# Paced loads, fewer waits and a reordered norm tail in a row-scan and linear-attention kernel

## The edit

- The sync engine's loads of the second to fourth weights, of the last rows of x and of all constants no longer are issued at once, but each after a given row of scan 0. x comes in four pieces in place of three.
- GpSimd and VectorE drop waits that others imply in each step. The wait for GpSimd's rest moves from VectorE to TensorE, ahead of the low products.
- In the last step of scans 1 and 3 the high products come behind the low products of the step before, with no filling product. At the turn from scan 1 to scan 2 VectorE makes the halves that the first row of image 2 needs first, and ScalarE copies the folded projection.
- Token-major turns start at step 20 of scan 3, not 16.
- In both norms the statistics of all runs but the last ones are merged by one `bn_aggr` ahead of the member product (GpSimd multiplies the variance by the count), so that member product and last `bn_aggr` are smaller: 60 columns for 216 and 36 for 96. The member product in the middle of scan 3 goes.
- The shift is made by GpSimd. The first scale and the high weights of the queries are made by ScalarE, the high weights of the keys straight from the root on VectorE.
- The key sums `sums` are kept in PSUM, not SBUF.

```diff
--- before.py
+++ after.py
@@ -54,6 +54,8 @@
 MEMBERS = 4
 STAT_RUNS = NCH // 2 + 1
+LAST_RUNS = (2, 1)
+MERGED_COUNT = (CHUNK // 2 * (STAT_RUNS - 2), CHUNK * (GROUPS_OF - 1))
...
+MERGED_AT = STEPS - 5
 FILL = 128
+TURNED_AFTER = 2 * SLAB + SLAB // 2
...
@@ -210,13 +217,14 @@
         proj_ps = bank[0:4] + [bank[6], bank[5]]
         fold_ps, gather_ps, small_ps = bank[7], bank[4], bank[5]
         bias_ps = bank[4:6]
+        sums_ps = bank[7][:, 0:HEADS]
         den_ps = bank[6:8] + bank[2:4]
         back_ps = bank[4:6]
         stats_ps = bank[6]
         z_ps = bank[0:4]
         rows_of = slice(0, C), slice(C, P)
-        x_loaded = [sem(f"x_loaded{n}") for n in range(3)]
+        x_loaded = [sem(f"x_loaded{n}") for n in range(4)]
         w_loaded = [sem(f"w_loaded{k}") for k in range(SCANS)]
...
@@ -253,7 +263,7 @@
         fin_ready = [sem(f"fin_ready{n}") for n in range(len(STORES))]
-        X_PIECES = (CH, 4 * CH, H)
...
@@ -337,6 +347,13 @@
             return (n // 2, slice(W - CH * (n + 1), W - CH * (n - 1))) if n < NCH - 2 else \
                 (STAT_RUNS - NCH + n, slice(W - CH * (n + 1), W - CH * n))
+        def stats_of_run(n, run):
+            runs = (STAT_RUNS, GROUPS_OF)[n] - LAST_RUNS[n]
+            if run < runs:
+                return (stats1, stats2)[n][:, run, :]
...
@@ -348,13 +365,22 @@
         @block.sync
         def _(sp):
             sp.dma_start(wts[:, 0], conv_w[0]).then_inc(w_loaded[0], 16)
-            for n, end in enumerate(X_PIECES[1:], 1):
-                first = X_PIECES[n - 1]
-                sp.dma_start(images[0][:, first:end, :], x[:, first:end, :]).then_inc(x_loaded[n], 16)
-            for k in range(1, SCANS):
-                sp.dma_start(wts[:, k], conv_w[k]).then_inc(w_loaded[k], 16)
+            for n in (1, 2):
+                here = slice(X_PIECES[n - 1], X_PIECES[n])
+                sp.dma_start(images[0][:, here, :], x[:, here, :]).then_inc(x_loaded[n], 16)
+            sp.wait_ge(row_done, rows(0, 5))
+            sp.dma_start(wts[:, 1], conv_w[1]).then_inc(w_loaded[1], 16)
+            sp.wait_ge(row_done, rows(0, 14))
+            here = slice(X_PIECES[2], X_PIECES[3])
+            sp.dma_start(images[0][:, here, :], x[:, here, :]).then_inc(x_loaded[3], 16)
+            sp.wait_ge(row_done, rows(0, 19))
+            sp.dma_start(wts[:, 2], conv_w[2]).then_inc(w_loaded[2], 16)
+            sp.wait_ge(row_done, rows(0, 33))
+            sp.dma_start(wts[:, 3], conv_w[3]).then_inc(w_loaded[3], 16)
+            sp.wait_ge(row_done, rows(0, 42))
             for to, of in ((cst[:, :], consts), (rows_cst[:, :, :], places)):
                 sp.dma_start(to, of).then_inc(consts_loaded, 16)
+            sp.wait_ge(row_done, rows(0, 52))
             for to, of in ((wqk[:, :, :], w_qk), (wv[:, :], w_v), (wo[:, :], w_o), (norm[:, :], norms)):
                 sp.dma_start(to, of).then_inc(proj_loaded, 16)
             sp.wait_ge(ones_ready, 2)
...
@@ -377,13 +403,6 @@
             def rest(k, s):
                 pool.wait_ge(high_ready, states(k, s))
-                if k == 0:
-                    pool.wait_ge(x_loaded[x_piece(s)], 16)
-                elif k == 2:
-                    pool.wait_ge(columns_turned, 4 * SLABS)
-                    pool.wait_ge(row_done, rows(1, STEPS))
-                else:
-                    pool.wait_ge(row_done, rows(k - 1, max(1, STEPS - s)))
                 nc.gpsimd.tensor_tensor(rest_ring[:, step_of(k, s) % RING, :], source_row(k, s), high_of(k, s), ALU.subtract)\
                     .then_inc(rest_ready, 1)
...
@@ -442,6 +463,9 @@
                                 rest_of_weights(kk, i // 2)
                     if k == 1:
                         prepare_tail(s)
+            pool.wait_ge(first_runs_ready[0], 1)
+            nc.gpsimd.tensor_scalar(merged[0][:, 2:3], merged[0][:, 2:3], float(MERGED_COUNT[0]), None, ALU.mult)\
...
@@ -455,10 +479,22 @@
                 pool.wait_ge(var_ready[n], 2)
                 nc.gpsimd.tensor_tensor(root[n][:, :], var[n][:, :], minus_half[:, :], ALU.pow).then_inc(root_ready[n], 1)
+            def shifted(n):
+                pool.wait_ge(var_ready[n], 3)
+                pool.wait_ge(root_ready[n], 1)
+                nc.gpsimd.tensor_scalar(shift[n][:, :], neg_mean[n][:, :], root[n][:, :], norm_b[:, n:n + 1], ALU.mult,
+                                        ALU.add).then_inc(shift_ready[n], 1)
             reciprocal_root(0)
+            shifted(0)
             for u in range(UNITS):
                 low_of_queries(u)
+            pool.wait_ge(first_runs_ready[1], 1)
+            nc.gpsimd.tensor_scalar(merged[1][:, 2:3], merged[1][:, 2:3], float(MERGED_COUNT[1]), None, ALU.mult)\
+                .then_inc(merged_ready[1], 1)
             reciprocal_root(1)
+            shifted(1)
...
@@ -472,7 +508,10 @@
                 for _ in range(n):
                     nc.tensor.matmul(to[:, :], warm[:, 0:P], warm[:, :], start=True, stop=True)
-            def fill(k):
+            def fill(k, s):
+                if k % 2 and s >= STEPS - 1:
+                    return
...
@@ -491,12 +530,16 @@
                 if s == 1:
                     pe.wait_ge(w_low_ready[k], 2 if k == 0 else TAPS)
+                if k % 2 and s == STEPS - 1:
+                    pe.wait_ge(high_ready, states(k, s))
                 pe.wait_ge(down_ready, states(*before_step(k, s)))
                 for d in TAP_ORDER:
                     to, of = columns(d)
                     nc.tensor.matmul(convolved(k, s)[:, to], w_low[:, k, d, :], down_of(*before_step(k, s))[:, of],
                                      start=False, stop=False, skip_group_check=True)
-                fill(k)
+                fill(k, s)
+                if s < STEPS or k % 2 == 0:
+                    pe.wait_ge(rest_ready, rests(k, s))
                 pe.wait_ge(low_ready, states(*before_step(k, s)))
                 for n, d in enumerate(TAP_ORDER):
...
@@ -520,13 +563,12 @@
                                             start=True, stop=True, skip_group_check=True)
                 last.then_inc(tok_done, 1)
-            def members(n, first, end):
-                runs = member_stats[n].shape[2]
-                to = stats_ps[:, 0:MEMBERS * runs * STAT].rearrange("p (m r s) -> p m (r s)", m=MEMBERS, r=runs)
-                return nc.tensor.matmul(to[:, :, first * STAT:end * STAT], groups,
-                                        member_stats[n][:, :, first:end, :].rearrange("p m r s -> p m (r s)"), start=True,
-                                        stop=True, skip_group_check=True)
+            def members(n):
+                pe.wait_ge(spread_ready[n], 1)
+                of = member_stats[n]
+                nc.tensor.matmul(stats_ps[:, 0:MEMBERS * of.shape[2]], groups, of[:, :, :].rearrange("p m c -> p (m c)"),
+                                 start=True, stop=True, skip_group_check=True).then_inc(members_done[n], 1)
             def fold_projections():
...
@@ -545,19 +587,17 @@
-                    if s < STEPS:
+                    if s < STEPS - k % 2:
                         high_products(k, s + 1)
                     elif k % 2 == 0:
                         high_products(k + 1, 1)
                     low_products(k, s)
-                    if k == SCANS - 1 and s >= 2 * SLAB and s % SLAB in (0, 1):
-                        token_major(2 * (s // SLAB - 2) + s % SLAB)
-                    if k == SCANS - 1 and s == STEPS - 1:
-                        pe.wait_ge(spread_ready[0], 1)
-                        members(0, 0, STAT_RUNS - 2)
+                    if k % 2 and s == STEPS - 1:
+                        high_products(k, STEPS)
+                    if k == SCANS - 1 and s >= TURNED_AFTER and (s - TURNED_AFTER) % SLAB < 2:
+                        token_major(2 * ((s - TURNED_AFTER) // SLAB) + (s - TURNED_AFTER) % SLAB)
             keep_busy(2)
-            pe.wait_ge(spread_ready[0], 2)
-            members(0, STAT_RUNS - 2, STAT_RUNS).then_inc(members_done[0], 1)
+            members(0)
             keep_busy(4)
...
@@ -718,47 +758,46 @@
                 if i:
                     output(i - 1)
             output(GROUPS_OF - 1)
-            pe.wait_ge(spread_ready[1], 1)
-            members(1, 0, GROUPS_OF).then_inc(members_done[1], 1)
+            members(1)
         @block.vector
         def _(dve):
             def wait_for_source(k, s):
-                if k == 0:
+                if k == 0 and x_piece(s) != x_piece(s - 1):
                     dve.wait_ge(x_loaded[x_piece(s)], 16)
-                elif k == 2:
-                    dve.wait_ge(columns_turned, 4 * SLABS)
-                    dve.wait_ge(row_done, rows(1, STEPS))
-                else:
-                    dve.wait_ge(row_done, rows(k - 1, max(1, STEPS - s)))
+                if k and s == 1:
+                    dve.wait_ge(row_done, rows(1, STEPS) if k == 2 else rows(k - 1, STEPS - 1))
             def high_state(k, s):
```

(135 more changed lines are left out.)

## The computation

```python
def step(prev, cur):                       # four scans: down, up, left to right, right to left
    new = cur + relu(row_conv(prev, K))    # conv of width 9, 64 -> 64 channels, over one row of 64
    return new, new
y = dir_scan(y, k_td, reverse=False); y = dir_scan(y, k_dt, reverse=True)
yt = swapaxes(y, 1, 2)
yt = dir_scan(yt, k_lr, reverse=False); yt = dir_scan(yt, k_rl, reverse=True)
...
residual = x
xn = group_norm(x, gn1_w, gn1_b)           # 32 groups of 2 channels
q, k, v = split(conv1x1(xn, w_qkv))        # 4 heads of 32
q = elu(q) + 1; k = elu(k) + 1
k_sum = k.sum(tokens)
kv = einsum('bhnd,bhne->bhde', k, v)
out = einsum('bhnd,bhde->bhne', q, kv) / (einsum('bhnd,bhd->bhn', q, k_sum) + 1e-6)
out = group_norm(conv1x1(out, w_out), gn2_w, gn2_b)
return out + residual
```

## Where the time went without the edit

| what | us |
|---|---|
| median of 3 runs | 209.54 (208.47 to 210.6) |
| the profiled execution, its time | 209.2 |
| its span on the slowest core (core 1) | 207.3; the other cores 204.3 to 206.5 |
| TensorE busy | 184.7 (89%) in 4405 products |
| VectorE busy | 147.4 (71%) |
| ScalarE, GpSimd busy | 103.4, 88.5 |
| TensorE idle in a turn of tokens during scan 3, ended by the DMA of the low rows | 2.1 in 2 waits, the longest 1.9 |
| TensorE idle while a high state is made, in all of scans 0 to 2 | 3.3 of the group's 5.1 |
| mean granted clock of TensorE on core 1 | 0.932 |

### One profiled run, no edit

One profiled execution on the slowest core, in us unless ns is written; L12 is line 12 of the kernel. 1 busy time (PEld: TensorE's weight loads), 2 busy tenths in 40 slices (PEclk: granted clock), 3 DMA queues, 4 the chain that ended last, 5 costly groups with the idle time before them and its releaser, 6 DMA issues.

```text
span 207.3 us, 11493 instructions; the slowest of 8 cores (204.3 to 207.3 us)
## 1 busy us (share of the span) xinstructions
PE 184.7 (89%) x4405; PEld 153.2 (74%) x4405; DVE 147.4 (71%) x842; ACT 103.4 (50%) x382; POOL 88.5 (43%) x311
## 2 busy tenths in 40 slices
PE   6779999999999999899999999999996899998910
PEld 1668999888888987688888888888876568954300
DVE  0755667777777667777777777777874787677963
ACT  3335666435777767333333333444443656982022
POOL 8345576548664443244344344343432201744030
PEclk9885899999999999879999999999995899997995
DMA  5980000000000000000000001211211000000005
GB/s 133 253 199 8 5 8 3 5 3 3 6 3 5 3 6 6 0 6 3 6 5 3 5 3 26 53 36 44 53 36 42 9 0 3 0 0 3 0 2 202
DMA packets 5942, 6.17 MB, mean 30 GB/s; under 512 B 1216, under 2 KB 4800, under 8 KB 5888
## 3 DMA queue, kind: packets, MB, share of 16 engines
q1 hardware_dynamic: 5744, 5.38, 10.2%
q10 hardware_dynamic: 144, 0.07, 0.1%
HBM read 3.02 MB, written 1.05 MB: 20 GB/s over the span
## 4 chain that ended last, share of the span: by engine, by line
PE 77%; DVE 9%; issue 5%; DMA 5%; ACT 1%; POOL 1%; DVEq 0%; SPq 0%
PE bank L486 27%; PE bank L503 15%; PE bank L497 14%; PE bank L477 8%; PE bank L630 3%; DMA low_high<-low_rows 3%; PE bank L693 3%; DMA image<-x 2%; PE bank L601 2%; PE bank L616 1%; PE bank L683 1%; PE bank L660 1%; DVE fin L958 1%; DVE agg L845 1%; DVE high_ring L740 1%
## 5 line engine op out<-in xcount | busy, mean ns | idle before, releaser
L497 PE MATMUL bank<-down_ring,w_low 128*128 128x32 f16 x1260 | 69.9, 177 | 0.0
L387 POOL TENSOR_TENSOR rest_ring<-image,high_ring 128x32 f32<-128x32 f32 x187 | 45.9, 245 | 55.7 <-DVE high_ring L740 53.8
L967 ACT ACTIVATE down_ring<-high_ring 128x32 f16<-128x32 f16 x189 | 43.0, 227 | 49.3 <-DVE high_ring L740 46.3
L486 PE MATMUL bank<-high_ring,w_high 128*128 128x32 f16 x945 | 55.2, 180 | 5.1 <-DVE high_ring L740 3.3
L477 PE MATMUL bank<-warm 128*128 128x128 f16 x252 | 55.9, 222 | 0.0
L503 PE MATMUL bank<-low_ring,w_high 128*128 128x32 f16 x945 | 54.2, 179 | 1.3 <-issue 1.2
L747 DVE SCALAR_TENSOR_TENSOR low_ring<-bank,rest_ring 128x32 f16<-128x32 f32 x187 | 35.8, 192 | 27.2 <-PE bank L503 14.8
L497 PEld LDWEIGHTS bank<-down_ring,w_low 128*128 128x128 f16 x1260 | 49.8, 97 | 0.0
L486 PEld LDWEIGHTS bank<-high_ring,w_high 128*128 128x128 f16 x945 | 36.4, 97 | 17.8 <-DVE high_ring L740 4.2
L503 PEld LDWEIGHTS bank<-low_ring,w_high 128*128 128x128 f16 x945 | 37.1, 97 | 2.4 <-DVE low_ring L747 0.2
L740 DVE SCALAR_TENSOR_TENSOR high_ring<-bank,image 128x32 f16<-128x32 f32 x187 | 35.6, 190 | 2.8 <-PE bank L486 1.5
(11 more groups left out here) (115 smaller groups left out, 205.2 us busy)
## 6 DMA issues: line engine op xcount, KB each, us to landing
wts<-conv_w SPq DMA_DIRECT2D x4, 320.0 KB, 9.8
image<-x SPq DMA_DIRECT2D x1, 768.0 KB, 8.2
out<-fin SPq DMA_DIRECT2D x3, 256.0 KB, 2.5
high_ones<-high_rows SPq DMA_DIRECT2D x14, 32.0 KB, 2.3
low_high<-high_rows SPq DMA_DIRECT2D x14, 32.0 KB, 2.5
low_high<-low_rows SPq DMA_DIRECT2D x14, 32.0 KB, 1.9
rows_cst<-places SPq DMA_DIRECT2D x1, 256.0 KB, 11.7
out<-fin SPq DMA_DIRECT2D x2, 128.0 KB, 1.9
```

The lines of the kernel that those rows point to most:

```text
L387: nc.gpsimd.tensor_tensor(rest_ring[:, step_of(k, s) % RING, :], source_row(k, s), high_of(k, s), ALU.subtract)\
L486: last = nc.tensor.matmul(convolved(k, s)[:, to], w_high[:, k, d, :], high_of(*before_step(k, s))[:, of], start=n == 0, stop=False, skip_g ...
L497: nc.tensor.matmul(convolved(k, s)[:, to], w_low[:, k, d, :], down_of(*before_step(k, s))[:, of], start=False, stop=False, skip_group_chec ...
L967: act.activation(down_of(k, s), high_of(k, s), ACT.Copy, scale=1.0 / LOW_SCALE).then_inc(down_ready, 1)
```

## Forecast, written ahead of the run

The prediction took TensorE to set the scans' pace, with gains only where it stands still and in the serial tail. Terms summed to 7.6 us, about 202; about one was taken off for new waits: 203.0 us, range 200.5 to 206.8.

## Timing with the edit

The edit cost 6.0% of the run time.

The changed kernel takes 222.44 us (220.81 to 222.84, 4 runs) against 209.49 us for the kernel before: ratio 1.0603, 95% interval 1.0527 to 1.0678. It is 13 us slower. Its profiled execution has spans of 217.0 to 218.9 us on the eight cores. Of the runs of the last experiment the highest, 207.62 us, counts as a slow run, 1.5% above the fastest of that kernel (204.51), and the ratios leave such runs out.

The account below looks back on a forecast made before the run.

Parts of the forecast that it names:

- the strongest way to a slower kernel: TensorE at its issue limit: a separate wait in each of 250 steps, 36 ns each, 9 us, 211 us; chance 0.04.
- pace setter: In the four scans TensorE, busy 29.50 of 30 us in a quiet stretch, was taken to set the pace.
- Start: At the start, pacing was to relieve instruction loading taken to be behind the bulk transfers: about 1.5 us.
- Token turns four steps later and the small member product gone: In scan 3, later turns remove 1.9 us of TensorE idle; member product and new order at its end give 0.6.
- Turn of the image: At the turn, two of four half rows leave the path, high products overlap, folded copy moves: about 0.8 us.
- Waits dropped on VectorE and GpSimd: In the scans, dropping these should give nothing by itself, because TensorE sets the pace.
- Second norm: In the tail, aggregation from 0.60 to about 0.32 us, a shorter member product, shift and scale off VectorE about 0.4.
- First norm: In the tail, aggregation from 1.15 to about 0.43 us, a shorter member product, shift and scale off VectorE about 0.4.
- Key sums in PSUM: In the tail, low key sums taken to wait on the SBUF port; from 0.92 to 0.15 us, gain 0.8.

Follow-up runs that it names:

- the last experiment: The changed kernel with the wait for GpSimd's rest back on VectorE and all sync-engine loads issued at once again; 205.46 us (204.51 to 207.62).

## Afterwards

### Why the prediction was wrong

The prediction was 203.0 us with 0.87 for a faster kernel. The kernel takes 222.44 us. The kernel before took 209.49 us beside it, and 209.94 us (13 runs) beside the kernels of the experiments. "Step s" below is the stretch from one high state to the next, counted over all four scans.

**The main cause is one wait, moved from VectorE to TensorE.** With that wait alone put back on VectorE the changed kernel takes 203.56 us, 18.9 us less. In the changed kernel TensorE waits for GpSimd's rest (source minus high state) ahead of the low products. That made two waits at one product, and in the trace the wait for the low state, the later one, is on a semaphore instruction of its own (250 at L543, none at L542). The weight load then starts 0.12 us after the low state, and not 0.06. The ring of low products and low state sets the pace, so each of the 250 steps with both waits gets longer: over the steps 128 to 186 a step takes 0.657 us in the mean, against 0.578 us with the wait back on VectorE and 0.592 us before. With only the order of the two waits turned round, so that the late semaphore is held by the product itself, the kernel takes 208.61 us, 13.8 us less. With a redundant wait put at the same place of the kernel before, and nothing else, that kernel goes from 209.94 to 226.71 us. So the cost is neither the number of instructions nor, for the most part, the data waited for. It is what the late semaphore has to pass. In the trace of the changed kernel the separate semaphore instruction starts 0.04 us after the end of the low state and takes 0.05 us, and the weight load follows 0.03 us later.

What inside TensorE makes the longer path the traces do not show. They show its size, 0.06 us more from the low state to the next weight load, in the changed kernel and in the kernel before with the extra wait (0.115 us in both), and 0.053 us where the product holds the late wait itself.

**The step that failed** was the weighing of this wait. The prediction named it as the strongest way to a slower kernel, but as an issue limit: 36 ns a wait (29.50 us over the 821 products of the earlier trace rows give that for a product), 9 us, 211 us in all, with a chance of 0.04 for slower. No run shows that price: an extra instruction whose semaphore comes a little earlier costs at most 0.009 us a step in the quiet stretch 128 to 186. One whose semaphore comes last costs 0.07 to 0.08. So the mechanism was another and the size double, 18.9 us. Behind it stands a reading that failed: the prediction looked at TensorE's busy share, 29.50 of 30 us, and called TensorE the pace setter. But that share counts each product with about 180 ns, though the products of a set start 25 ns apart. TensorE's weight loads were busy 26.16 of the same 30 us, and in the step at 60.59 us they ended at 60.78 and went on at 60.85. The pace was that of the ring from the low products over VectorE's low state to the next low products, and the weight load for the low state came 0.05 to 0.06 us after it. That path got 0.062 us longer (0.115 for 0.053), and it was paid in full: the step got 0.071 to 0.079 us longer (0.657, against 0.586 with the waits swapped and 0.578 with the wait back on VectorE).

**A second cost of the same move.** The rest had slack on VectorE and has less on TensorE. In steps 14 to 52 GpSimd also splits weights and makes the rest late. With the waits in the cheap order, these 38 steps take 24.57 us, against 22.02 us with the rest waited for on VectorE: 2.55 us. The whole kernel takes 5.05 us more (208.61 against 203.56); the other half is spread over the scans, and which part of it is the extra instruction and which the rest was not tried.

**The lower clock is hardly a cause.** The mean granted clock fell from 0.932 to 0.812, but the step is 0.65 us already between 12 and 20 us, at a granted clock of 1.00. In the steps 14 to 186 of the changed kernel, 91 ran at 1.00 and took 0.650 us (median), and 58 at 0.50 and took 0.667: that is about 1 us in all. With the wait back on VectorE the clock came back too (0.942 to 0.981).

**The gain of the other parts** was put at 7.6 us (its terms as written add up to 7.7), cut to about 6.5. With the wait for the rest back on VectorE it is 6.4 us (209.94 to 203.56). That the two agree is in part luck: the first norm, the turn and the key sums gave 1.9 us less than expected, and parts expected to give nothing made up for it. The terms, by that kernel or the changed one against the kernel before:

- Start, expected 1.5: the first 14 steps fall from 9.84 to 8.25 us, 1.6. With all loads issued at once they take 9.49 us, and a stop of 1.11 us comes back at the same product; so 1.2 of the 1.6 are the pacing on this core. On the other cores a stop of 1.1 to 3.35 us comes back.
- Token turns four steps later and the small member product gone, expected 1.9 and part of 0.6: steps 186 to 246 fall from 38.80 to 36.43 us, 2.4. No wait for the DMA of the low rows is left. But the long stop on that DMA was one core's, the slowest: the seven other cores of the kernel before took 36.84 to 37.17 us in these steps, and gain 0.4 to 0.75.
- Turn of the image, expected 0.8: 4.64 to 4.24 us, so 0.4. The first state of scan 2 starts 0.63 us after the last low products of scan 1 (79.43 to 80.06), 1.02 before (82.70 to 83.72). But the next high state now stands behind both half rows on VectorE: 0.94 us after the first state, 0.78 before.
- Waits dropped on VectorE and GpSimd, expected 0: the quiet steps 128 to 186 fall from 34.35 to 33.50 us. Nearly all of it, 0.8 us, are three long steps of the kernel before, of 0.72, 0.90 and 0.90 us; all other steps are as long in both (median 0.576 and 0.575). The three stand at the same places (135, 156 and 177) on all 8 cores of the kernel before, with the extra wait on TensorE or without, and on none of the 32 cores of the four kernels that drop the waits. One of the four has its loads unpaced, so pacing is not what took the long steps away. In step 156 VectorE stands idle 0.27 us ahead of a new row. That the dropped waits are the cause was not tried by themselves. Four more long steps of the kernel before (8, 51, 72 and 115), on all 8 cores, take 0.28 to 0.39 us more than the usual 0.576; the kernel with the wait back on VectorE has none of them.
- Second norm, expected 0.8 (0.28 by the aggregation, 0.15 by the member product, 0.4 by the shift): from the end of the output products to the first final row 3.73 us before (197.48 to 201.21), 2.89 after (209.53 to 212.42), 0.84. The sum is right, though the member product itself fell by only 0.05 (0.48 to 0.43).
- First norm, expected about 1.3: from the last row to the main set of key products 5.32 us before (163.01 to 168.33) and 5.07 after (175.62 to 180.69), 0.25. The aggregation did fall from 1.15 to 0.43 us, but VectorE then waited, as its timeline in the changed kernel shows:

```profile
177.01 0.43 DVE L894 BATCH_NORM_AGGREGATE agg<-bank 128x2 f32<-128x60 f32 x1 [0.52 <-PE bank L570]
...
178.39 0.35 DVE L904 TENSOR_SCALAR wqk_high<-wqk,root,norm_w 128x128 f16<-128x128 f32 x1 [0.65 <-POOL root L480]
179.41 0.34 DVE L910 SCALAR_TENSOR_TENSOR wqk_low<-wqk,scale,wqk_high 64x128 f16<-64x128 f32 x1 [0.67 <-ACT scale L1088]
```

  The high key weights are there at 178.74, and the first key product starts at 180.06. In between TensorE works through four filling products (0.86 us) and the bias products (0.53 us), and ScalarE makes the scale only after two token copies. From the member product to the first key product TensorE's own sequence of filler, token turns and bias takes 3.52 us (176.54 to 180.06), as it did before (163.91 to 167.42). So the gain in the norm was turned into idle time of VectorE by a sequence that was sized for the longer norm; no run here tried less filler.
- Key sums in PSUM, expected 0.8: the low sums fell from 0.90 to 0.16 us,

```profile
194.54 0.16 DVE L947 TENSOR_TENSOR sums_low<-bank,sums_high 128x4 f16<-128x4 f32 x1
```

  but VectorE next waits for an exponential of ScalarE (0.72 us), so that the path to the first spread of the reciprocals shrank only from 4.13 us (181.91 to 186.04) to 3.79 (194.27 to 198.06). GpSimd's q_low product was in work in both kernels, 181.90 to 183.06 and 194.26 to 195.42. Before, the low sums, with both inputs in SBUF, ended at 183.07, together with GpSimd's product (183.06); the key sums just ahead of them, with one input in PSUM, took 0.15 us (181.98 to 182.13) while that product was in work. After, with one input in PSUM, the low sums took their 0.16 us in the middle of it. That fits a wait for GpSimd, as the prediction took it; that it is one on an SBUF port the traces do not show.

### What to carry to other kernels

A wait is not free because its data are early: one more of them in each step took the kernel before from 209.94 to 226.71 us. Look which wait of an instruction comes last and let the instruction hold that one itself: here the order of the two waits alone made 222.44 us into 208.61. The early one may sit on a separate instruction (at most 0.009 us a step in the quiet stretch), or better on another engine with slack (203.56 us). A busy share of 98% on one engine (29.50 of 30 us here) does not show that it sets the pace, if its instructions overlap, as products of 180 ns that start 25 ns apart do: look at its starts, or at its weight loads (26.16 us), and follow the ring of the step through both engines before adding anything to it. And when a serial part that filler covers gets shorter, look whether the filler now is the longer of the two, as with the 3.52 us of TensorE's sequence in the first norm.

### What the runs showed of the hardware

- From the end of VectorE's low state to the dependent weight load on TensorE: 0.053 us with the semaphore held by the product itself (the kernel before), 0.115 us through a separate semaphore instruction (the changed kernel, and the kernel before with the extra wait). A separate wait for the rest, which ended a little earlier, cost at most 0.009 us a step in the quiet stretch.
- Half the clock cost the steps little: in the kernel before a step took 0.600 us at a granted clock of 0.50 (16 to 22 us), the lower of its two levels, and 0.575 us at 1.00; in the changed kernel 0.667 and 0.650 us.
- Bulk loads of the start go with a stop of TensorE of 0.85 to 3.35 us at a product that waits for no semaphore, on all 8 cores of both unpaced kernels compared, and on none of the 24 cores of the three paced ones. Its weight loads went on 1.24 to 1.55 us after a 16 KB packet of the queue of kind "instruction" had ended. That this packet holds TensorE's instructions fits all cores, but the profile does not say whose they are.
